# First stage unrolled as a pipeline over image pairs, with VectorE adding x to the convolution out of PSUM

## The diff under test

`prepare` loads three pairs of x instead of two, stores the three copies of the filters by one transfer, and no longer loads M. The first stage becomes a straight list of 20 turns (from -2 to 17). In turn `it` TensorE convolves pair `it`, transposes the centred x of `it + 1`, makes the frequency step of `it - 2`, centres `it + 2` and transposes the residual sum of `it`. ScalarE adds the batch norm's bias to x in place; VectorE multiplies the convolution in PSUM by the scale and adds that x. Both norms' variances lie side by side in one tile; ScalarE takes a square root (`square_root`), VectorE the reciprocal and one Newton step. GpSimd scales xc_t and u_t. M is loaded in turn 14, its maxima are taken after the last turn.

```diff
-            for q in range(2):
-                sp.dma_start(keep["x_in"][q][:], x_pairs[q]).then_inc(keep["x_loaded"][q], 16)
-            sp.wait_ge(filt_saved, 4)
-            for copy_of in range(3):
-                at = NIMG * CH + NK * copy_of
-                sp.dma_start(d["z"][:, :, at:at + NK], filt_z[:]).then_inc(filt_stored, 16)
-            for row, n, src in ((0, KF, d["M_plus"]), (KF, KF, d["M_minus"]), (2 * KF, KU, d["M_u"])):
-                for i in range(NBR):
-                    rows, m = slice(i * NK + row, i * NK + row + n), src[i].rearrange("k d e -> k (d e)")
-                    if i < NBR - 1:
-                        sp.dma_start(keep["m_raw"][0][rows, :], m).then_inc(keep["m_loaded"], 16)
-                    else:
-                        for h in range(2):
-                            sp.dma_start(keep["m_raw"][1][KI * h + row:KI * h + row + n, :],
-                                         m[:, h * M_COLS // 2:(h + 1) * M_COLS // 2]).then_inc(keep["m_loaded"], 16)
-            sp.wait_ge(filt_stored, 48)
...
+            for q in range(3):
+                sp.dma_start(keep["x_all"][:, TOK * q:TOK * q + TOK], x_pairs[q]).then_inc(keep["x_loaded"][q], 16)
+            sp.wait_ge(filt_saved, 12)
+            sp.dma_start(d["z"][:, :, NIMG * CH:ZCOLS], filt_z[:].rearrange("p a t k -> p a (t k)")
+                         ).then_inc(filt_stored, 16)
...
+        def roots_of(it):
+            return slice(0 if there(it + 1) else 64, 128 if there(it - 1) else 64)
...
+            for it in TURNS:
+                if there(it - 2):
+                    sp.wait_ge(z_saved, NTOK * (it - 2) + NTOK)
+                    sp.dma_start(d["z"][:, :, 128 * (it - 2):128 * (it - 2) + 128],
+                                 z_sb[:].rearrange("p c (a n) -> p (c a) n", n=128)).then_inc(z_stored, 16)
+                if not there(it):
+                    continue
+                if there(it + 3):
+                    sp.wait_ge(rt_ready, NTOK * it + NTOK)
+                    sp.dma_start(x_of(it + 3), x_pairs[it + 3]).then_inc(x_loaded[it % 3], 16)
+                sp.wait_ge(x1_done, NTOK * it + NTOK)
+                sp.dma_start(d["x1"][it], x1_t[:].rearrange("p c n -> p (c n)")).then_inc(x1_stored, 16)
+                if it == NPAIR - 2:
+                    for row, n, src in ((0, KF, d["M_plus"]), (KF, KF, d["M_minus"]), (2 * KF, KU, d["M_u"])):
...
+            for it in TURNS:
+                for c in range(NCONV):
+                    if there(it):
+                        convolve(it, c)
+                    if c < 4 and there(it + 1):
+                        turn_x(it + 1, 2 * c)
+                        turn_x(it + 1, 2 * c + 1)
+                    if c >= 4 and there(it - 2):
+                        for k in range(3 * (c - 4), min(3 * (c - 4) + 3, NTOK)):
+                            step1(it - 2, k)
                 for c in range(NTOK):
+                    if c < NCONV and there(it + 2):
+                        center(it + 2, c)
+                    if there(it):
+                        turn_r(it, c)
...
+            def square2(q, h):
+                if h == 0:
+                    act.wait_ge(u_centered, q + 1)
+                else:
+                    act.wait_ge(u_centered_late, 2 * q + 2)
+                if there(q - 1):
+                    act.wait_ge(ssq2_done, 2 * (q - 1) + h + 1)
+                v = slice(HALF * h, HALF * h + HALF)
+                nc.scalar.activation(sq2[:, v, :], u_t[q % 2][:, v, :], ACT.Square).then_inc(sq2_done, 1)
+            def add_bias(q):
+                act.wait_ge(cen_ready, NCONV * q + NCONV)
+                nc.scalar.activation(x_of(q), x_of(q), ACT.Identity, bias=keep["bn"][:, 1:2]).then_inc(biased, 1)
...
+            for it in TURNS:
+                if there(it + 1):
+                    for c in range(NTOK):
+                        copy_x(it + 1, c)
+                if there(it - 1):
+                    for h in range(2):
+                        square2(it - 1, h)
+                if there(it + 1):
+                    add_bias(it + 1)
+                if there(it - 2):
+                    for c in range(NTOK):
+                        save_z(it - 2, c)
                 for c in range(NCONV):
+                    if there(it + 2):
+                        signs(it + 2, c)
+                    if c == 1 and (there(it + 1) or there(it - 1)):
+                        square_root(it)
...
+            for it in TURNS:
+                if there(it - 2):
+                    q = it - 2
+                    pool.wait_ge(root_done, it + 1)
+                    for c in range(4 if q < NPAIR - 1 else 2):
+                        scaled_by_root(nc.gpsimd, u_t[q % 2], c, 64).then_inc(u_done, 1)
+                if there(it - 1):
+                    q = it - 1
+                    pool.wait_ge(mean2_done, q + 1)
+                    if there(q - 2):
+                        pool.wait_ge(z_ready, NTOK * (q - 2) + NTOK)
+                    for c in (2, 3):
+                        v = slice(2 * c, 2 * c + 2)
+                        nc.gpsimd.tensor_tensor(u_t[q % 2][:, v, :].rearrange(groups, n=CH),
+                                                x1_t[:, v, :].rearrange(groups, n=CH),
+                                                mean2[:, 16 * c:16 * c + 16].unsqueeze(2).to_broadcast([NB, 16, CH]),
+                                                ALU.subtract).then_inc(u_centered_late, 1)
+                if there(it):
+                    pool.wait_ge(root_done, it + 1)
+                    for c in range(4):
+                        scaled_by_root(nc.gpsimd, xc_t[it % 2], c, 0).then_inc(normed, 1)
             pool.wait_ge(peaks_done, len(M_PIECES))
             nc.gpsimd.partition_all_reduce(keep["peak"][:], keep["peaks"][:], 128, bass.bass_isa.ReduceOp.max)
...
+            def residual(q, c):
+                g = NCONV * q + c
+                if c == 0:
+                    dve.wait_ge(biased, q + 1)
+                dve.wait_ge(conv_ready, g + 1)
+                v = x_of(q)[:, CW * c:CW * c + CW]
+                nc.vector.scalar_tensor_tensor(v, p_conv[:, g % 2, 0:CW], keep["bn"][:, 0:1], v,
+                                               ALU.mult, ALU.add).then_inc(r_done, 1)
...
+            def variance(it):
+                s = roots_of(it)
+                if there(it + 1):
+                    dve.wait_ge(ssq1_done, 2 * (it + 1) + 2)
+                if there(it - 1):
+                    dve.wait_ge(ssq2_done, 2 * (it - 1) + 2)
+                nc.vector.scalar_tensor_tensor(var[:, s], ssq[:, s], 1.0 / CH, epsilon[:, s],
+                                               ALU.mult, ALU.add).then_inc(var_done, 1)
+            def root_part(it, k):
+                s = roots_of(it)
+                if k == 0:
+                    dve.wait_ge(deviation_done, it + 2)
+                    nc.vector.reciprocal(guess[:, s], deviation[:, s]).then_inc(root_step, 1)
+                    return
+                dve.wait_ge(root_step, 3 * (it + 1) + k)
+                if k == 1:
+                    nc.vector.tensor_tensor(work[:, s], guess[:, s], guess[:, s], ALU.mult).then_inc(root_step, 1)
+                elif k == 2:
+                    nc.vector.scalar_tensor_tensor(work[:, s], work[:, s], -0.5, var[:, s],
+                                                   ALU.mult, ALU.mult).then_inc(root_step, 1)
+                else:
+                    if there(it):
+                        dve.wait_ge(normed, 4 * it + 4)
+                    if there(it - 2):
+                        dve.wait_ge(u_done, 4 * (it - 2) + 4)
+                    nc.vector.scalar_tensor_tensor(root[:, s], work[:, s], 1.5, guess[:, s],
+                                                   ALU.add, ALU.mult).then_inc(root_done, 1)
...
+            for it in TURNS:
+                before, now, after = there(it - 1), there(it), there(it + 1)
+                if before:
+                    mean_sum(it - 1, 0)
+                if now:
+                    residual(it, 0)
+                if before:
+                    mean_sum(it - 1, 1)
+                    mean_scale(it - 1)
+                if now:
+                    residual(it, 1)
+                if before:
+                    center_u(it - 1)
+                if now:
+                    residual(it, 2)
+                if after:
+                    sums1(it + 1, 0)
+                if now:
+                    residual(it, 3)
+                if after:
+                    sums1(it + 1, 1)
+                if now:
+                    residual(it, 4)
+                if before:
+                    sums2(it - 1, 0)
+                if now:
+                    residual(it, 5)
+                if before:
+                    sums2(it - 1, 1)
+                if now:
+                    residual(it, 6)
+                if before or after:
+                    variance(it)
```

(121 more changed lines are left out.)

288 lines of the change are left out of this document (83 added, 205 removed).

## The computation

```python
def reference(x, ...):
    x = x + conv_ref(ln_c(x), weight, gamma, beta, bn_mean, bn_var)   # conv of signs, batch norm, + ln_c(x)
    t = to_tokens(x)                                                  # (32, 3136, 64)
    t = t + ffn_ref(ln_t(t), sigma, phi, M_u, M_plus, M_minus, log_weights, gumbel)
    return from_tokens(t, x)

def ln_c(v, eps=1e-06):        # over channels; ln_t: over the last axis, eps 1e-05
    m = mean(v, axis=1); s = var(v, axis=1)
    return (v - m) / sqrt(s + eps)
```

## Where the time went without the edit

| of the kernel before | |
|---|---|
| launch, median of three | 1637.34 us |
| profiled execution | 1645.81 us |
| its span | 1643.9 us |
| busy in the span: TensorE, VectorE, ScalarE, GpSimd | 1320.2, 1098.6, 815.8, 659.5 us |
| from 380 to 500 us, 120 us of stage one: TensorE busy | 100.61 us |
| VectorE, ScalarE, GpSimd busy there | 102.22, 74.97, 94.08 us |
| granted TensorE clock there, share of full speed | 0.96 |
| share of the DMA engines there | 0.39 |
| function table loads of ScalarE in the span | 1, of 1.28 us |

### Its profile

The page is one execution under the profiler, slowest core; times in us unless marked ns, Lnnn a source line. Parts: engine busy times, 40 slices in busy tenths (PEclk is TensorE's granted clock), DMA queues, the critical chain, the costliest instruction groups (busy, mean ns, idle before and its releaser), DMA issues. The chain is left out here.

```text
span 1643.9 us, 36604 instructions
## 1 busy us (share of the span) xinstructions
PE 1320.2 (80%) x13633; PEld 902.3 (55%) x13633; DVE 1098.6 (67%) x1492; ACT 815.8 (50%) x1517; POOL 659.5 (40%) x665
## 2 busy tenths in 40 slices
PE   1467888888888888867897999999999991867756
PEld 1244444444444444432686898998998980433323
DVE  5268888888888888886665777775776760433323
ACT  0344666666666666644554565564565650222222
POOL 1046777777777777760012232322323222000000
PEclk9988999999999999985798999999999996878888
DMA  9911334434444334335189998997989876987883
GB/s 144 70 70 65 129 128 129 129 131 130 129 129 132 129 132 129 108 100 154 56 231 270 279 288 261 272 261 218 276 252 269 264 217 215 362 345 273 345 338 159
DMA packets 187818, 317.15 MB, mean 193 GB/s; under 512 B 23029, under 2 KB 162647, under 8 KB 171159
## 3 DMA queue, kind: packets, MB, share of 16 engines
q1 hardware_dynamic: 173190, 257.40, 52.9%
q0 software_dynamic: 14592, 59.26, 10.0%
HBM read 162.86 MB, written 153.76 MB: 193 GB/s over the span
## 5 line engine op out<-in xcount | busy, mean ns | idle before, releaser
L939 POOL DMA_DIRECT2D w_scratch<-wf x256 | 151.3, 595 | 467.2 <-ACT y_sb L1117 406.7
L998 PE MATMUL ring<-v_mov,m_sta 105*128 105x128 f16 x4096 | 234.0, 219 | 0.0
L998 PEld LDWEIGHTS ring<-v_mov,m_sta 105*128 105x128 f16 x4096 | 231.5, 98 | 0.4
L554 PE MATMUL p_conv<-signs_padded,conv_w 128*128 128x448 bf16 x1008 | 198.2, 354 | 11.7 <-ACT conv_y L620 11.7
L658 POOL TENSOR_TENSOR conv_y<-conv_y,x_in 128x448 f32<-128x448 f32 x112 | 180.5, 1626 | 40.1 <-ACT conv_y L620 32.6
L1134 DVE COPY hf<-ring 128x512 f32<-128x512 f32 x256 | 168.7, 689 | 26.8 <-PE ring L998 25.8
L1117 ACT ACTIVATE hf<-ring 128x512 f32<-128x512 f32 x256 | 153.0, 598 | 58.6 <-PE ring L998 56.7
L526 PE MATMUL p_rt<-ident,conv_y 128*98 128x128 f32 x512 | 92.0, 319 | 96.9 <-DVE x_t L739 53.9
L1267 PE MATMUL p_out<-w_in,last_masked 128*98 128x512 f32 x256 | 143.4, 645 | 25.4 <-DMA w_in<-w_scratch 25.4
L1323 ACT ACTIVATE out_sb<-p_turn 128x392 f32<-128x392 f32 x128 | 62.7, 498 | 196.6 <-PE p_turn L1279 188.2
L554 PEld LDWEIGHTS p_conv<-signs_padded,conv_w 128*128 128x128 bf16 x1008 | 96.6, 97 | 115.6 <-issue 18.9
(11 more groups left out here) (140 smaller groups left out, 2228.4 us busy)
## 6 DMA issues: line engine op xcount, KB each, us to landing
z_in<-z_scratch SPq DMA_DIRECT2D x32, 1076.5 KB, 8.4
z_scratch<-z_sb SPq DMA_DIRECT2D x16, 2048.0 KB, 8.9
y_scratch<-y_sb SPq DMA_DIRECT2D x32, 1024.0 KB, 9.2
yt<-y_scratch SPq DMA_DIRECT2D x64, 512.0 KB, 6.5
w_scratch<-wf POOLq DMA_DIRECT2D x256, 128.0 KB, 5.4
w_in<-w_scratch SPq DMA_DIRECT2D x8, 4096.0 KB, 15.0
x_in<-in_x SPq DMA_DIRECT2D x16, 1568.0 KB, 11.0
x_scratch<-x_t SPq DMA_DIRECT2D x16, 1568.0 KB
```

Of the source, the lines that this page charges most:

```text
L554: mm = nc.tensor.matmul(p_conv[:, c % 2, 0:CW], keep["conv_w"][:, t, :], pad[:, rows, t % 3:t % 3 + WID], start=(t == 0), stop=(t == 8))
L939: nc.gpsimd.dma_start(w_units[u, h, s, c], wf[64 * c:64 * c + 64, 2 * h + s].rearrange("p (g n) -> p g n", n=256)).then_inc(w_stored, 16)
L998: mm = nc.tensor.matmul(bank[:, 2 * NF * i:2 * NF * i + 2 * NF], m_sta[:, 2 * e + 1 - n:2 * e + 3 - n, :].rearrange("k b d -> k (b d)"), v ...
```

## Expected

Handovers between engines bound a pair before; ScalarE's order was expected to set the new turn. Savings of 37 + 15 - 13 = 39 us gave 1598 us, range 1558 to 1640.

## Timing with the edit

New time over old: 0.9751, so faster.

The changed kernel took 1594.87 us (median of four runs, 1594.29 to 1601.45) against 1637.49 us before (median of four, those of the page before and one more): a ratio of 0.9751, 95% interval 0.9713 to 0.9789, so 42.6 us or 2.5% faster. The prediction was 1598 us. The time is close by luck: none of its three terms came out as sized, the largest of them, the shorter turn, did not come at all, and a term that it did not have made up for part of that, as the profile shows.

The account below looks back on a forecast made before the run.

Parts of the forecast that it names:

- three terms: 37 us from shorter turns, 15 us from the filter store ahead of stage one, 13 us given back.
- the shorter turn: Stage one's turn per image pair falls from 40.84 us to 38.5 us; 16 pairs save 37 us.
- ScalarE's order sets the new turn: Stage one: ScalarE squares, waits for GpSimd, adds the bias, then copies z; TensorE's third frequency step waits for that.
- A turn of 38.5 to 39 us: Stage one: 22 us to the z copy plus 17 us of TensorE work make 39 us, with some overlap 38.5.
- the 22 us foreseen: ScalarE begins copying z out only at about 22 us into each turn of stage one.
- not 17: TensorE's convolution, frequency steps and transposes after the wait for z were to take another 17 us per turn.
- 16 pairs saving 37 us: Stage one: turns of 38.5 us in place of 40.84 us save 37 us over 16 pairs.
- One store of the filters instead of three saving 15 us ahead of stage one: Front of the kernel: one store in 420-byte pieces instead of three in 140-byte pieces saves about 15 us.
- Fill, drain and the maxima at the end, 13 us back: Stage one: two more pipeline turns and the maxima of M moved to the end give back about 13 us.
- The way to the other side, a turn of 42.5 us: Stage one: two ScalarE table reloads per turn, 1.3 us each, and stretched GpSimd scalings; 1663 us; slower given 0.13.

## Review

### Why the prediction came out near the time, with its terms wrong

The main cause of the measured 42.6 us is not the unrolled turns but the two changes beside them, the filters stored by one transfer and M loaded late. With the old loop of turns kept and only these two made, the kernel was already 35.2 us faster (ratio 0.9788 against 0.9751 of the whole change): stage one began 25.1 us earlier, and the convolution took 622.1 us in place of 633.6 from its first to its last matmul, mostly because the first turn no longer waited for M and its maxima. Up to the building of M (the matrix that the second stage multiplies with) the unrolled turns added nothing to that: TensorE got there at 724.7 us with the old loop and at 727.1 us with the new. The rest of the gain is read from the profile alone, since the intervals of the two ratios overlap: the building of M took 26.7 us in place of 36.4 before and 36.9 in that run, with TensorE's granted clock at 1.00 in place of 0.50. Why the clock differs there is open, and no run has the unrolled turns with the start of before.

Point by point:

- **ScalarE's order sets the new turn: right.** The prediction had ScalarE add the bias and only then copy z (the result of the frequency step) out of PSUM, with TensorE's third frequency step of the turn waiting for it. TensorE waits there for 4.55 us in each middle turn. With the bias moved behind the rest of ScalarE's turn the kernel took 1531.1 us, and with z copied ahead of the second square too it took 1493.3 us, at 33.05 us a turn.
- **A turn of 38.5 to 39 us: wrong, this is the step that failed.** It measured 40.92 us, no gain on 40.84. The copy of z began at 388.13, 19.4 us into the turn that began at 368.74, earlier than the 22 us foreseen. But from TensorE's restart to the turn's end it took 20.9 us (388.75 to 409.67) and not 17. The prediction had no term for the clock, and behind the wait it was granted at 0.50 for some 6 us, which cost 3.4 us; without these 3.4 us it would have been 17.5. The Trainium skill, in "TensorE: Matmul & The Clock Gate", section "What's actually happening", says that the throttled state is the default and that activity releases it. Behind this wait the trace agrees: with TensorE busy again the clock was back at 1.00 after those 6 us. And with z copied earlier, so that the wait was gone, the clock was 1.00 from 380 to 500 us, and the turn lost 7.9 us where the wait itself had been 4.6.
- **16 pairs saving 37 us: too much, and from another place.** The stretch from the first to the last matmul of the convolution shrank from 633.6 to 606.1 us, by 27.5 us. Some 11 us of that had been the wait for M and its maxima in the first turns before: with only M loaded late, that stretch took 622.5 us with the old loop. The rest lies in the first turns too: the first two, which have no frequency step and so no wait for it, took 26.0 and 32.0 us, against 32.3 and 44.7 us in the old loop with the filters stored at once and M loaded late. Filling and draining gave that back.
- **One store of the filters instead of three saving 15 us ahead of stage one: mis-sized, it was 22.1 us** (61.82 to 39.69). With the filter store alone changed in the old kernel, stage one began 23.7 us earlier; with only M loaded late, 5.5 us.
- **Fill, drain and the maxima at the end, 13 us back: 16.5 us** (from stage one's begin to the first convolution 17.1 to 27.9 us, from the last convolution to the building of M 47.7 to 53.4 us). Of this the maxima are only about 2 us, as the old loop with M loaded late had them.
- **The building of M at another clock: not in the prediction**, 9.7 us. 27.5 + 22.1 - 16.5 + 9.7 = 42.8 us, where the prediction had 37 + 15 - 13 = 39. That the sums agree is luck: a shortfall of 9.5 us in the turns and 3.5 us in filling and draining was made up by 7.1 us more at the front and by 9.7 us that nobody had foreseen.
- **The way to the other side, a turn of 42.5 us, did not come.** It needed two reloads of ScalarE's function table in each turn, and slower scalings on GpSimd. GpSimd's scalings took 1.90 us each, as before. There is one table load in the whole stage, of 1.28 us, at 62.20 us, ahead of the first square root; the signs, copies and squares between the 18 square roots ran without another. The Trainium skill, in "ScalarE: Activation LUTs", section "Table sets: the hidden batching unit", says that the square root and the exponential lie in different sets, and that cheap functions lie in every set; the trace agrees with both, if the sign and the square are counted among the cheap ones: the exponential ran in `prepare` behind a load of its own at 2.29 us, and the square root had this second one.

### What to carry to other kernels

When work of several units is put side by side in one turn, write down for each in-order engine what its next instruction waits for, and put the work that frees another engine's buffer ahead of work that nobody waits for yet: here one block moved to the end of ScalarE's turn and a few copies moved forward were worth about 100 us, after the whole rewrite of the turns had been worth nothing up to the building of M. Price a wait on TensorE with the clock behind it, not by its length alone. And take a change apart before the credit is given: the store of the filters in one transfer and the later load of M carried most of it.

### What the runs showed of the hardware that I had not expected

- A wait of 4.55 us on TensorE was followed by about 6 us at a granted clock of 0.50. With the bias last in ScalarE's turn, a wait of 1.76 us, with another of 0.94 us and 3.6 us of work ahead of it, was followed by half clock in some turns and by full clock in others of the same execution (36.6 and 34.9 us a turn).
- In the building of M with the old loop (one store, M late), TensorE was busy for 5.00 of 5.00 us in six stretches one after another, 30 us, with the clock at 0.50, which never rose; in the changed kernel the same matmuls ran at 1.00 throughout. The rule of the Trainium skill quoted above, that activity releases the throttle, does not hold for this stretch as the trace shows it; the measurement decides.
- The filters, stored in runs of 140 bytes by three transfers of 560 KB, took 32.2 us to land (median of the three), and 24.7 us when M was not loaded behind them; stored in runs of 420 bytes by one transfer of 1680 KB they took 11.3 us (11.9 with the old loop). No run separates the length of the runs from the number of transfers.
- The reciprocal of 98 x 128 elements on VectorE took 0.95 us, against 0.28 us for each of the other operations of the Newton step on the same tile.
